# Four graph layers on one core: adjacency fetched as bytes from another queue, masks made from byte pairs, five transpose banks in layer 0, other places for the side work

## The chip, the cores and the metric

The kernel runs on one core of one Trainium2 chip. Its time is the device time of one launch in microseconds (us). The kernel before took 5542.12 us, the median of three runs (5539.22, 5542.12 and 5545.42).

## The reference, cut to what matters

Eight graphs (batches) of 2048 nodes with 64 features each go through four attention layers that share one adjacency `adj` of shape (8, 2048, 2048) in int32, whose entries are 0 or 1. Every layer is followed by a residual add and a layer norm.

```python
# layer 0: softmax over the row, rank-one scores
e = leaky_relu(src[:, :, None] + dst[:, None, :], 0.2)
e = where(adj > 0, e, NEG_INF); attention = softmax(e, axis=-1)
h = elu(attention @ Wh + x @ W_res);  x = layernorm(x + layernorm(h) * gamma + beta)
# layer 1: softmax over the column, rank-one scores
coefs = softmax(where(adj > 0, leaky_relu(f1 + f2, 0.01), NEG), axis=1)
x = layernorm(x + elu(coefs @ seq_fts))
# layer 2: four heads, scores = q k^T / 8, softmax over the row, mean of the heads
# layer 3: cosine similarity, softmax over the column
x = layernorm(x + softmax(beta * dots / denom + mask, axis=1) @ x)
```

## The kernel before, in words

**Stages.** The batches go in four pairs. For each pair four layers run one after the other: layer 0 (`NODES`, class `Rows` without heads), layer 1 (`LINE`, class `Columns`), layer 2 (`ATTEND`, class `Rows` with four heads) and layer 3 (`COSINE`, class `Columns` with `cosine`). A stage index `k` counts batch and layer: `k % 8` is 0 and 1 for layer 0 of the pair's two batches, 2 and 3 for layer 1, 4 and 5 for layer 2, 6 and 7 for layer 3. A step works on one tile of 128 graph nodes against all 2048: 32 steps in layers 0, 1 and 3 of a pair, 128 in layer 2.

**Queues.** The order on every engine is written out by hand, and engines meet through semaphores alone. An engine takes its instructions in order, so a waiting one holds up all behind it.

**A step of layer 0**, tile `n`. ScalarE (ACT) computes the leaky scores of tile `n+2` into `probs` (L865), copies chunks 1 and 3 of tile `n` out of PSUM (L896) and does the exponential of tile `n+1` (L884). VectorE (DVE) copies chunks 0 and 2 of tile `n` (L1000), makes the mask of tile `n+3` (L305) and adds the mask of tile `n+2` with the row's lowest value (L978). TensorE (PE) transposes tile `n` in four chunks of four 128x128 pieces (L771) and multiplies half of the tile pair before (L785).

**The adjacency.** It is read once per pair, in layer 0. SyncE's queue loads a row of tiles (128 x 2048 int32) with `adj_rows` (L291) into one of two buffers of `adj_in`; the load of row `n` waits until the mask of row `n-2` is made (`adj_used`). `make_mask` (L305) turns it into bytes, which as an 8-bit float are 0 for an edge and 123 for none, and these stay in `mask` for all four layers. Layer 3 uses `adj_in` again for its scaled features and for a diagonal matrix of norms, so the first two rows of the next pair wait for layer 3's side work (`side_made`) and for the masks of its first batch to be read (`c_edges`).

**PSUM** has eight banks of 512 floats. Layers 0 and 2 take the banks 4, 5 and 6 in turn for transposed chunks (`T0`, `TURN = 3`): a chunk's transposes wait until the chunk three places earlier has been copied out. Layer 2 holds its scores in banks 0 to 3. Layer 0 has none, and there the side work takes banks 0 and 1, and banks 2 and 3 lie idle. Layer 1 builds its masked scores in banks 0 to 3; its first items are written by PE (`lead`, L1119) after the last transposes of layer 0 and ahead of layer 0's last product.

**Side work.** While a stage runs, the engines also finish the stage before (ELU, residual, layer norm: `finish_vector`, `finish_scalar`) and prepare the operands of the next one (`prepare_tensor`, then `prepare_out` on DVE or ACT: L367 to L394). Tables say at which half step (slot) each piece stands in the order: `FINISH_SLOTS`, `UNIT_SLOTS`, with two slots to a step, and `UNITS_BY_ACT` says which units ACT copies out. DVE has the others.

Of the kernel before, what the change touches and what calls it, by code (L numbers as in the profile page):

```python
# [8 lines left out]
I32 = mybir.dt.int32  # L9
ALU = mybir.AluOpType  # L10
# [4 lines left out]
BANK = 512  # L15
# [12 lines left out]
def build(nc, x, adj, w0, w0_t, a0, gamma, beta, w1, w1_t, b1, a1, ba1, a2, ba2,  # L28
# [10 lines left out]
    with ctx:  # L39
# [55 lines left out]
        probs_t = turned[:, :, :, :].rearrange("p s a b -> p (s a b)").rearrange("p (s n) -> p s n", s=GROUP)  # L95
        diag = adj_in[:, 1, :].bitcast(F32)
# [13 lines left out]
        S0, T0, O0, C0 = 0, N, N + 3 * BANK, N  # L110
        PAIRS = (0, 2 * BANK)
        SIDE = (6 * BANK, 7 * BANK)
        TURN = 3
# [102 lines left out]
        def finished_before(k):  # L216
# [23 lines left out]
        )  # L240
        UNITS_BY_ACT = ((0, 2, 4, 6), (0, 2, 4, 6), (), (), (0,), (), (0, 2, 4, 6), (0, 2, 4, 6))
# [38 lines left out]
        adj_landed = [sem(f"adj_landed{s}") for s in range(2)]  # L280
# [7 lines left out]
        def adj_rows(sp, q, n):  # L288

            rows = adj.rearrange("b (t p) j -> b t p j", p=P)  # L290
            sp.dma_start(adj_in[:, n % 2, :], rows[2 * q + n // T, n % T]).then_inc(adj_landed[n % 2], 16)  # L291
# [10 lines left out]
        def make_mask(dve, q, n):  # L302

            dve.wait_ge(adj_landed[n % 2], (q * T + n // 2 + 1) * 16)
            dve.tensor_scalar(mask[:, n // T, n % T, :], adj_in[:, n % 2, :], 1.0, -NO_EDGE,  # L305
                              ALU.subtract, ALU.mult, saturate=False).then_inc(adj_used, 1)

# [326 lines left out]
        class Rows:  # L634
# [49 lines left out]
            def table(self):  # L684
# [23 lines left out]
                for g, (key, reader) in enumerate(order):  # L708
                    self.at[key] = T0 + (g % TURN) * BANK
                    self.freed[key] = order[g - TURN][1] if g >= TURN else None  # L710

# [351 lines left out]
        class Columns:  # L1063

            def __init__(self, q, cosine):
                self.q, self.cosine = q, cosine
# [26 lines left out]
        def columns_tensor(pe, r):  # L1093
# [53 lines left out]
            def lead(n):  # L1147
                if n == 0:
                    if cosine:
                        pe.wait_ge(r_leaky, r.rows_before * 2)  # L1150
                    for u in (-2, -1):
# [196 lines left out]
        for q in range(B // 2):  # L1348
            layers += [Rows(q, False), Columns(q, False), Rows(q, True), Columns(q, True)]
# [10 lines left out]
        with nc.Block() as block:  # L1360
            @block.sync
            def _(sp):
                for b in range(2):
                    load_nodes(sp, b)
                for n in range(2):
                    adj_rows(sp, 0, n)
                for q in range(B // 2):
                    k = q * PAIR
                    for n in range(2, 2 * T):
                        if q > 0 and n == 6:  # L1370
                            sp.wait_ge(finished, finished_before(k - 1) + 2)
                            load_nodes(sp, 2 * q + 1)
                        if q > 0 and n == 12:
                            store_nodes(sp, k - 1)
                        sp.wait_ge(adj_used, q * (2 * T) + n - 1)
                        adj_rows(sp, q, n)
                    k = q * PAIR + 6
                    if 2 * q + 2 < B:
                        sp.wait_ge(finished, finished_before(k) + 2)
                        load_nodes(sp, 2 * q + 2)  # L1380
                        sp.wait_ge(adj_used, (q + 1) * (2 * T))
                        sp.wait_ge(side_made, made_by_unit[k + 1, 7])
                        sp.wait_ge(c_edges, (q + 1) * (8 * T) - 2 * T)
                        for n in range(2):
# [66 lines left out]
```

## Time and profile before

| | |
|---|---|
| median of three runs | 5542.12 us |
| the profiled execution: its own time / its span | 5532.2 us / 5530.4 us |
| PE busy | 5062.0 us (92%) |
| ACT busy | 4632.6 us (84%) |
| DVE busy | 4204.1 us (76%) |
| GpSimd (POOL) busy | 24.1 us |
| adjacency loads | 128 of 1024 KB, median 4.8 us from issue to landing |
| masks made (L305) | 128, 1218 ns each |

Busy time is a sum over stages of different make: the shares of the whole say little about one stage, so the rows below are taken stage by stage. PE's busy time includes matmuls that are pipelined. The "idle before" of a group of instructions is time in which its engine stood still right ahead of it, with the instruction that ended the wait.

### The profile page before, as it was taken

To read this page: it belongs to the slowest core of one execution; us is meant where nothing else is said; L and a number is where in the kernel's file an instruction comes from. 1 tells how busy PE (TensorE), PEld (TensorE's weight loads), DVE (VectorE), ACT (ScalarE), POOL (GpSimd) and SP (SyncE) were. 2 spreads that over 40 slices of the span, in tenths; PEclk is the share of its full clock that TensorE was granted. 3 is DMA by queue.
4 is the path that set the end of the run, shared out by engine and by line. 5 is a ranking of instruction groups with operands and counts; after the bars stand their busy time and mean duration, and the time that the engine had idled before them with its cause. 6 is when DMAs were issued, how large, how long until landed. Compare 5 with 4: busy or idle time off the path is not lost. (4 is left out here: it accounts for less than half of the span.)

```text
span 5530.4 us, 89943 instructions
## 1 busy us (share of the span) xinstructions
PE 5062.0 (92%) x36012; PEld 2975.8 (54%) x36012; DVE 4204.1 (76%) x7013; ACT 4632.6 (84%) x4919; POOL 24.1 (0%) x16
## 2 busy tenths in 40 slices
PE   6789999998878999999877899999987789999997
PEld 5545666654544666665354466665535446656543
DVE  6887778776888877877588877787769887777765
ACT  6888888889887888888987888888898788888888
POOL 0000000000000000000000000000000000000000
PEclk9989999999999999999998999999999999999999
DMA  4300000000420000000051000000005100000000
GB/s 151 107 1 1 1 1 1 1 1 24 153 84 1 1 1 1 1 1 1 24 175 62 1 1 1 1 1 1 1 27 188 47 1 1 1 1 1 1 1 8
DMA packets 55390, 149.16 MB, mean 27 GB/s; under 512 B 38208, under 2 KB 38592, under 8 KB 38592
## 3 DMA queue, kind: packets, MB, share of 16 engines
q1 hardware_dynamic: 54976, 143.41, 7.6%
q8 instruction: 288, 4.72, 0.4%
q14 instruction: 126, 1.03, 0.1%
HBM read 139.20 MB, written 4.19 MB: 26 GB/s over the span
## 5 line engine op out<-in xcount | busy, mean ns | idle before, releaser
L1000 DVE COPY turned<-ps 128x512 f32<-128x512 f32 x1792 | 1139.7, 685 | 677.1 <-PE ps L771 675.0
L771 PE MATMUL ps<-ident,probs 128*128 128x128 f32 x10240 | 1315.9, 281 | 189.0 <-DVE turned L1000 91.0
L771 PEld LDWEIGHTS ps<-ident,probs 128*128 128x128 f32 x10240 | 1107.1, 141 | 687.3 <-issue 391.8
L875 ACT ACTIVATE probs<-ps,head_bias 128x1024 f32<-128x1024 f32 x1024 | 1138.0, 1112 | 332.0 <-PE ps L745 322.1
L884 ACT ACTIVATE probs<-probs,lowest 128x2048 f32<-128x2048 f32 x640 | 1284.1, 2006 | 4.3 <-DVE lowest L978 4.3
L785 PE MATMUL ps<-turned,nodes 128*64 128x256 f32 x10240 | 1261.2, 389 | 0.0
L745 PE MATMUL ps<-feat_t,query 64*128 64x512 f32 x4096 | 1027.5, 613 | 4.2 <-DVE lowest L1270 2.8
L785 PEld LDWEIGHTS ps<-turned,nodes 128*64 128x64 f32 x10240 | 687.7, 138 | 395.3 <-issue 118.9
L988 DVE CUSTOM_DVE_ANT_0 probs<-probs,mask,lowest 128x1024 f32<-128x1024 f32 x512 | 657.8, 1285 | 76.4 <-DVE lowest L988 3.0
L896 ACT ACTIVATE turned<-ps 128x512 f32<-128x512 f32 x768 | 452.7, 602 | 213.5 <-PE ps L771 213.4
L988 DVE CUSTOM_DVE_ANT_0 probs<-probs,mask 128x1024 f32<-128x1024 f32 x512 | 622.5, 1216 | 5.3 <-ACT probs L875 5.3
L745 PEld LDWEIGHTS ps<-feat_t,query 64*128 64x128 f32 x4096 | 372.3, 187 | 434.0 <-issue 412.8
L1133 PE MATMUL ps<-turned,v_norm 128*64 128x512 f32 x2048 | 531.5, 643 | 44.8 <-DVE v_norm L1257 31.8
L1211 ACT ACTIVATE turned<-turned,lowest 128x2048 f32<-128x2048 f32 x256 | 509.1, 1989 | 6.2 <-DVE lowest L1270 5.3
L1288 DVE CUSTOM_DVE_ANT_0 turned<-ps,probs 128x1024 f32<-128x1024 f32 x128 | 156.7, 1224 | 239.4 <-ACT probs L1207 166.3
L1187 ACT ACTIVATE turned<-query,row_bias 128x2048 f32<-128x2048 f32 x128 | 254.8, 1994 | 52.8 <-PE ps L1133 52.7
L978 DVE CUSTOM_DVE_ANT_0 probs<-probs,mask 128x2048 f32<-128x2048 f32 x128 | 292.6, 2286 | 4.9 <-ACT probs L865 3.5
L1204 ACT ACTIVATE probs<-query,cos_cols,norms 128x2048 f32<-128x2048 f32 x128 | 266.3, 2080 | 0.0
L1133 PEld LDWEIGHTS ps<-turned,v_norm 128*64 128x64 f32 x2048 | 131.6, 143 | 245.2 <-issue 183.2
L865 ACT ACTIVATE probs<-query,row_bias 128x2048 f32<-128x2048 f32 x128 | 256.7, 2009 | 4.0 <-DVE lowest L1288 2.2
L1207 ACT ACTIVATE probs<-probs 128x2048 f32<-128x2048 f32 x128 | 244.5, 1910 | 4.1
L1119 PE MATMUL ps<-ident_b,mask 128*128 128x128 fp8e5 x2048 | 159.3, 229 | 68.1 <-DVE lowest L1270 67.5
(145 smaller groups left out, 3877.2 us busy)
## 6 DMA issues: line engine op xcount, KB each, us to landing
adj_in<-in_adj SPq DMA_DIRECT2D x128, 1024.0 KB, 4.8
nodes<-in_x SPq DMA_DIRECT2D x8, 512.0 KB, 4.2
out<-tmp_a SPq DMA_DIRECT2D x8, 512.0 KB, 3.8
wv_sb<-in_wv SPq DMA_DIRECT2D x2, 64.0 KB, 2.2
probs<-in_wq_t SPq DMA_DIRECT2D x2, 64.0 KB, 2.5
probs<-in_wk_t SPq DMA_DIRECT2D x2, 64.0 KB, 2.4
probs<-in_bv SPq DMA_DIRECT2D x1, 128.0 KB, 3.0
w_sb<-in_w SPq DMA_DIRECT2D x2, 32.0 KB, 2.0
```

What stands on the lines that cost most here:

```text
L745: mm = pe.matmul(ps[:, S0 + col:S0 + col + BANK], query[rows, head % 2, t * P:(t + 1) * P], feat_t[rows, s, col:col + BANK], start=True, s ...
L771: mm = pe.transpose(ps[:, at + u * P:at + (u + 1) * P], probs[:, r.slot(n), j * P:(j + 1) * P], ident[:])
L785: mm = pe.matmul(ps[half:half + D, O0:O0 + 2 * P], nodes[:, s, j, :], turned[:, p % 2, j, :], start=(j < 2), stop=(j >= T - 2))
L875: act.activation(probs[:, r.slot(n), cols], ps[:, S0 + hf * HALF:S0 + (hf + 1) * HALF], ACT.Prelu, bias=head_bias[:, s, t, head:head + 1], ...
L884: act.activation(probs[:, r.slot(n), :], probs[:, r.slot(n), :], ACT.Exp, bias=lowest[:, n % SLOTS, 1:2], scale=-1.0, accum_out=denom[:, t ...
L896: act.activation(turned[:, p % 2, j0:j0 + size, (n % 2) * P:(n % 2 + 1) * P], ps[:, at:at + size * P].rearrange("p (a b) -> p a b", a=size ...
L978: dve.tensor_tensor_reduce(row, row, mask[:, s, t, :], GROW, HIGHEST, ALU.add, ALU.min, lowest[:, n % SLOTS, 1:2]).then_inc(r_masked, 2)
L988: dve.tensor_tensor_reduce(row, row, mask[:, s, t, hf * HALF:(hf + 1) * HALF], GROW, first, ALU.add, ALU.min, lowest[:, n % SLOTS, hf:hf + ...
L1000: dve.tensor_copy(turned[:, p % 2, j0:j0 + size, (n % 2) * P:(n % 2 + 1) * P], ps[:, at:at + size * P].rearrange("p (a b) -> p a b", a=siz ...
L1133: mm = pe.matmul(ps[up * D:(up + 1) * D, C0 + bank * BANK:C0 + (bank + 1) * BANK], v_norm[:, n % GROUP, :], probs_t[:, n % GROUP, q * BANK ...
L1204: act.activation(dst, query[:, s, :], ACT.Ln, bias=cos_cols[:, 1:2], scale=norms[:, s, t:t + 1]).then_inc(c_ln, 1)
L1211: act.activation(probs_t[:, n % GROUP, :], probs_t[:, n % GROUP, :], ACT.Exp, bias=lowest[:, n % 2, 2:3] if cosine else lowest[:, n % 2, 1:2],
```

## The change: what it does

1. **Loads.** `edge_rows` replaces `adj_rows`. GpSimd's queue issues the load, its destination is uint8 (`edge_in`, the same memory as `adj_in`, seen as bytes), so the transfer converts int32 to bytes on its way. There are four buffers of 2048 bytes per partition, and row `n` waits for the mask of row `n-4`. SyncE's queue keeps the node loads and the stores, which no longer stand between adjacency loads. The first four rows of the next pair stand behind the two norm instructions of `norms_pool` and behind the same three waits as before.
2. **Masks.** `make_mask` sees two neighbouring bytes as one 16-bit number, subtracts 257 and multiplies by -123: 1024 elements of 16 bits instead of 2048.
3. **Transpose banks.** Layer 0 takes banks 2 to 6 in turn, layer 2 banks 4 to 6 as before. Since layer 1's first items write banks 2 and 3, `lead` of layer 1 now waits until all four chunks of layer 0's last tile are copied out.
4. **Side places.** `FINISH_SLOTS`, `UNIT_SLOTS` and `UNITS_BY_ACT` have other numbers. In layer 3 ACT has no units left; in layer 0's second batch it has one more (unit 1), and in layer 2 another one.

```diff
+        edge_in = adj_in[:, :, :].bitcast(U8)
-        TURN = 3
+        TURN_BANKS = {False: tuple(i * BANK for i in range(2, 7)), True: tuple(i * BANK for i in range(4, 7))}
...
         FINISH_SLOTS = (
             (0, 1, 1, 2, 2, 3, 4),
-            (7, 8, 8, 9, 10, 11, 12, 13, 14, 15, 16, 17, 18, 19, 20),
-            (3, 4, 5, 6, 7, 8, 9, 10, 11, 12, 13, 14, 15, 15, 15),
+            (8, 9, 9, 10, 11, 12, 13, 14, 15, 16, 17, 19, 20, 21, 22),
+            (3, 3, 4, 4, 5, 6, 7, 8, 10, 12, 12, 14, 14, 15, 15),
...
-        UNITS_BY_ACT = ((0, 2, 4, 6), (0, 2, 4, 6), (), (), (0,), (), (0, 2, 4, 6), (0, 2, 4, 6))
+        UNITS_BY_ACT = ((0, 2, 4, 6), (0, 1, 2, 4, 6), (), (), (), (7,), (), ())
...
-        adj_landed = [sem(f"adj_landed{s}") for s in range(2)]
+        adj_landed = [sem(f"adj_landed{s}") for s in range(4)]
...
-            sp.dma_start(adj_in[:, n % 2, :], rows[2 * q + n // T, n % T]).then_inc(adj_landed[n % 2], 16)
+        def edge_slot(n):
+            return edge_in[:, n % 2, n // 2 % 2 * N:(n // 2 % 2 + 1) * N]
+        def edge_rows(pool, q, n):
+            pool.dma_start(edge_slot(n), rows[2 * q + n // T, n % T]).then_inc(adj_landed[n % 4], 16)
...
-            dve.wait_ge(adj_landed[n % 2], (q * T + n // 2 + 1) * 16)
-            dve.tensor_scalar(mask[:, n // T, n % T, :], adj_in[:, n % 2, :], 1.0, -NO_EDGE,
+            dve.wait_ge(adj_landed[n % 4], (q * T // 2 + n // 4 + 1) * 16)
+            dve.tensor_scalar(mask[:, n // T, n % T, :].bitcast(U16), edge_slot(n).bitcast(U16), 257.0, -NO_EDGE,
                               ALU.subtract, ALU.mult, saturate=False).then_inc(adj_used, 1)
...
-                    self.at[key] = T0 + (g % TURN) * BANK
-                    self.freed[key] = order[g - TURN][1] if g >= TURN else None
+                    self.at[key] = TURN_BANKS[self.heads][g % len(TURN_BANKS[self.heads])]
+                    back = g - len(TURN_BANKS[self.heads])
+                    self.freed[key] = order[back][1] if back >= 0 else None
...
                     if cosine:
                         pe.wait_ge(r_leaky, r.rows_before * 2)
+                    else:
+                        for c in range(4):
+                            pe.wait_ge(*r.rows.evacuated(2 * T - 1, c))
...
+                for n in range(4):
+                    edge_rows(pool, 0, n)
                 for q in range(B // 2):
+                    for n in range(4, 2 * T):
+                        pool.wait_ge(adj_used, q * (2 * T) + n - 3)
+                        edge_rows(pool, q, n)
                     for k in (q * PAIR + 6, q * PAIR + 7):
                         norms_pool(pool, k)
+                    if 2 * q + 2 < B:
+                        pool.wait_ge(adj_used, (q + 1) * (2 * T))
+                        pool.wait_ge(side_made, made_by_unit[q * PAIR + 7, 7])
+                        pool.wait_ge(c_edges, (q + 1) * (8 * T) - 2 * T)
+                        for n in range(4):
+                            edge_rows(pool, q + 1, n)
```

Line numbers of the changed kernel are larger by 2 to 10. The first place in the order is DVE in layer 0, second batch of the second pair, where it finishes the first batch: `tmp_a` is the layer norm in work, `root` its scale, L475 to L482 are gamma, beta and the residual. Before:

```order
L423 SCALAR_TENSOR_TENSOR root<-stat_a 128x16
L425 TENSOR_TENSOR root<-root,stat_b 128x16
L427 SCALAR_TENSOR_TENSOR root<-root,stat_a 128x16
L429 TENSOR_TENSOR tmp_a<-tmp_a,root 128x1024
L475 TENSOR_TENSOR tmp_a<-tmp_a,gamma_row 128x1024
L478 TENSOR_TENSOR tmp_a<-tmp_a,beta_row 128x1024
L1000 COPY turned<-ps 128x4x128 x2
L305 TENSOR_SCALAR mask<-adj_in 128x2048
L978 ISA probs,lowest<-probs,mask 128x2048
L978 ISA lowest 128x1
L482 TENSOR_TENSOR tmp_a<-nodes,tmp_a 128x1024
L411 TENSOR_REDUCE stat_a<-tmp_a 128x16
```

The same place in the changed kernel (L480, L483, L487 are gamma, beta and residual):

```order
L428 SCALAR_TENSOR_TENSOR root<-stat_a 128x16
L430 TENSOR_TENSOR root<-root,stat_b 128x16
L432 SCALAR_TENSOR_TENSOR root<-root,stat_a 128x16
L434 TENSOR_TENSOR tmp_a<-tmp_a,root 128x1024
L1006 COPY turned<-ps 128x4x128 x2
L311 TENSOR_SCALAR mask<-adj_in 128x1024
L984 ISA probs,lowest<-probs,mask 128x2048
L984 ISA lowest 128x1
L480 TENSOR_TENSOR tmp_a<-tmp_a,gamma_row 128x1024
L483 TENSOR_TENSOR tmp_a<-tmp_a,beta_row 128x1024
L487 TENSOR_TENSOR tmp_a<-nodes,tmp_a 128x1024
L1006 COPY turned<-ps 128x4x128 x2
```

Gamma and beta moved from the step of the scale to the next one, and the residual joined them; the mask (L305, now L311) has half the elements.

The second place is ACT in layer 3, first batch of the first pair, where the second batch's operands are prepared: L1204, L1207 and L1211 are the step's own three passes, L367 and L371 the side units. Before:

```order
L1204 ACTIVATE probs<-query,cos_cols,norms 128x2048
L1207 ACTIVATE probs<-probs 128x2048
L367 ACTIVATE probs<-ps,beta_scale 128x512
L371 ACTIVATE feat_t<-ps 128x512
L1211 ACTIVATE turned,denom<-turned,lowest 128x2048
L1204 ACTIVATE probs<-query,cos_cols,norms 128x2048
L1207 ACTIVATE probs<-probs 128x2048
```

Now:

```order
L1214 ACTIVATE probs<-query,cos_cols,norms 128x2048
L1217 ACTIVATE probs<-probs 128x2048
L1221 ACTIVATE turned,denom<-turned,lowest 128x2048
L1214 ACTIVATE probs<-query,cos_cols,norms 128x2048
L1217 ACTIVATE probs<-probs 128x2048
```

The side units are gone from ACT; DVE has them.

The third place is PE at the seam from layer 0 to layer 1 of the first pair: the last transposes (L771, now L777), layer 1's first items (L1119, now L1126) and layer 0's last product (L785, now L791). Before:

```order
L771 MATMUL ps<-ident,probs 128x128 [waits r_evac_act]
L771 MATMUL ps<-ident,probs 128x128 x3
L771 MATMUL ps<-ident,probs 128x128 [waits r_evac_dve]
L771 MATMUL ps<-ident,probs 128x128 x3
L1119 MATMUL ps<-ident_b,mask 128x128 [waits side_dve]
L1119 MATMUL ps<-ident_b,mask 128x128 x15
L785 MATMUL ps<-turned,nodes 64x256 [waits r_prod_out,r_evac_dve,r_evac_act]
L785 MATMUL ps<-turned,nodes 64x256 x15
L1119 MATMUL ps<-ident_b,mask 128x128 [waits c_used]
```

Now:

```order
L777 MATMUL ps<-ident,probs 128x128 [waits r_evac_act]
L777 MATMUL ps<-ident,probs 128x128 x3
L777 MATMUL ps<-ident,probs 128x128 [waits r_evac_dve]
L777 MATMUL ps<-ident,probs 128x128 x3
L1126 MATMUL ps<-ident_b,mask 128x128 [waits r_evac_act,side_dve,r_evac_dve]
L1126 MATMUL ps<-ident_b,mask 128x128 x15
L791 MATMUL ps<-turned,nodes 64x256 [waits r_prod_out,r_evac_dve,r_evac_act]
L791 MATMUL ps<-turned,nodes 64x256 x15
L1126 MATMUL ps<-ident_b,mask 128x128 [waits c_used]
```

The order is the same, but the first items also wait for the copies of ACT and DVE (`r_evac_act`, `r_evac_dve`), for which only the product behind them waited before.

## Rows read from the trace of the kernel before

**Rows 1.** Windows: one pair's stages, layers 0, 1, 2, 3.

```profile
core 0: us, PE busy (x) PEld busy (x) DVE busy (x) ACT busy (x) POOL busy (x), PEclk, DMA share, GB/s
1408.40:1623.10 214.70, 164.28 (x1259) 113.13 (x1259) 189.51 (x240) 176.02 (x199) 0.00 (x0) 0.94 0.44 152
1623.10:1785.50 162.40, 132.17 (x1011) 68.16 (x1008) 130.22 (x256) 133.66 (x110) 0.00 (x0) 0.91 0.00 1
1785.50:2576.50 791.00, 784.13 (x5491) 476.47 (x5490) 606.07 (x990) 652.36 (x776) 2.90 (x1) 1.00 0.00 1
2576.50:2777.10 200.60, 180.90 (x1242) 82.73 (x1239) 124.61 (x266) 195.18 (x145) 2.90 (x1) 0.97 0.05 17
```

**Rows 2.** Windows: layer 0 of the first pair; of the four pairs, their sum.

```profile
47.90:254.60 206.70, 161.70 (x1255) 115.61 (x1255) 181.20 (x223) 172.91 (x194) 0.00 (x0) 0.93 0.43 153
...
sum 850.70, PE 654.48 PEld 454.94 DVE 749.70 ACT 701.00 POOL 0.00; mean PE 163.62 PEld 113.74 DVE 187.42 ACT 175.25 POOL 0.00
```

**Rows 3.** Windows: layer 0 of the second pair cut into four stretches.

```profile
1412.40:1443.00 30.60, 14.50 (x70) 9.65 (x68) 25.55 (x34) 18.17 (x21) 0.00 (x0) 0.78 0.53 185
1443.00:1537.00 94.00, 83.03 (x680) 57.93 (x676) 87.70 (x102) 90.78 (x102) 0.00 (x0) 0.99 0.57 198
1537.00:1600.00 63.00, 42.81 (x332) 28.90 (x332) 56.59 (x71) 47.09 (x56) 0.00 (x0) 0.92 0.37 131
1600.00:1623.10 23.10, 21.56 (x177) 15.71 (x174) 15.95 (x28) 16.25 (x21) 0.00 (x0) 1.00 0.01 2
```

**Rows 4.** Waits in that layer 0: in all, times, longest (us).

```profile
PE ps L771 <- DVE turned L1000: 25.0, 10, 5.8
ACT turned L896 <- PE ps L771: 22.0, 19, 4.7
```

**Rows 5.** Groups by line, DVE, whole run (busy us, mean ns, idle before).

```profile
L305 DVE TENSOR_SCALAR mask<-adj_in 128x2048 uint8<-128x2048 int32 x128 | 155.9, 1218 | 0.2
...
L467 DVE TENSOR_SCALAR tmp_a<-mixed 128x1024 f32<-128x1024 f32 x8 | 5.5, 694 | 0.3
```

**Rows 6.** Windows: L305 alone in the four stretches of rows 3.

```profile
core 0: us, DVE busy (x), PEclk, DMA share, GB/s
1412.40:1443.00 30.60, 5.68 (x5) 0.78 0.53 185
1443.00:1537.00 94.00, 21.12 (x18) 0.99 0.57 198
1537.00:1600.00 63.00, 9.74 (x8) 0.92 0.37 131
1600.00:1623.10 23.10, 1.22 (x1) 1.00 0.01 2
```

**Rows 7.** Groups by line, ACT's side units in one layer 3.

```profile
L371 ACT ACTIVATE query<-ps 128x512 f32<-128x512 f32 x4 | 2.4, 588 | 2.8 <-PE ps L354 2.8
L371 ACT ACTIVATE feat_t<-ps 128x512 f32<-128x512 f32 x4 | 2.3, 583 | 0.0
L367 ACT ACTIVATE probs<-ps,beta_scale 128x512 f32<-128x512 f32 x2 | 1.3, 670 | 0.0
```

**Rows 8.** Timeline, PE at the seam from layer 0 to 1.

```profile
1620.71 2.10 PE L771 MATMUL ps<-ident,probs 128*128 128x128 f32 x16
1622.64 1.06 PE L1119 MATMUL ps<-ident_b,mask 128*128 128x128 fp8e5 x16
1623.63 3.67 PE L785 MATMUL ps<-turned,nodes 128*64 128x256 f32 x32
```

**Rows 9.** Timeline, ACT at the same seam and in layer 1 after it.

```profile
1623.34 3.88 ACT L1187 ACTIVATE turned<-query,row_bias 128x2048 f32<-128x2048 f32 x2
1627.35 0.38 ACT L905 ACTIVATE folded_in<-ps 128x256 f32<-128x256 f32 x1
...
1669.88 1.06 ACT L435 ACTIVATE tmp_b<-tmp_a 128x1024 f32<-128x1024 f32 x1 [7.60 <-DVE tmp_a L415]
```

**Rows 10.** DMA issues: count, KB each, median us to landing.

```profile
adj_in<-in_adj SPq DMA_DIRECT2D x128, 1024.0 KB, 4.8
nodes<-in_x SPq DMA_DIRECT2D x8, 512.0 KB, 4.2
```

More of the change, by code:

```diff
@@ L9 @@
 I32 = mybir.dt.int32
+U16 = mybir.dt.uint16
 ALU = mybir.AluOpType
@@ L108, in build @@
         ps = ctx.enter_context(nc.psum_tensor("ps", [P, 8 * BANK], F32))
-        S0, T0, O0, C0 = 0, N, N + 3 * BANK, N
+        S0, O0, C0 = 0, N + 3 * BANK, N
         PAIRS = (0, 2 * BANK)
         SIDE = (6 * BANK, 7 * BANK)
-        TURN = 3
+        TURN_BANKS = {False: tuple(i * BANK for i in range(2, 7)), True: tuple(i * BANK for i in range(4, 7))}
         landed = sem("landed")
@@ L286, in build @@
         diag_made = sem("diag_made")
-        def adj_rows(sp, q, n):
+        def edge_slot(n):
+            return edge_in[:, n % 2, n // 2 % 2 * N:(n // 2 % 2 + 1) * N]
+        def edge_rows(pool, q, n):
             rows = adj.rearrange("b (t p) j -> b t p j", p=P)
-            sp.dma_start(adj_in[:, n % 2, :], rows[2 * q + n // T, n % T]).then_inc(adj_landed[n % 2], 16)
+            pool.dma_start(edge_slot(n), rows[2 * q + n // T, n % T]).then_inc(adj_landed[n % 4], 16)
         def load_nodes(sp, b):
@@ L1063, in build, with __init__ @@
         class Columns:
-            def __init__(self, q, cosine):
-                self.q, self.cosine = q, cosine
+            def __init__(self, rows, cosine):
+                q = rows.q
+                self.rows, self.q, self.cosine = rows, q, cosine
                 self.k0 = q * PAIR + (6 if cosine else 2)
@@ L1348, in build @@
         for q in range(B // 2):
-            layers += [Rows(q, False), Columns(q, False), Rows(q, True), Columns(q, True)]
+            for heads in (False, True):
+                rows = Rows(q, heads)
+                layers += [rows, Columns(rows, heads)]
         def in_turn(eng, rows, columns):
@@ L1364, in _ @@
                     load_nodes(sp, b)
-                for n in range(2):
-                    adj_rows(sp, 0, n)
                 for q in range(B // 2):
                     k = q * PAIR
[L1369 to L1376, printed above, removed]
+                    if q > 0:
+                        sp.wait_ge(finished, finished_before(k - 1) + 2)
+                        load_nodes(sp, 2 * q + 1)
+                        store_nodes(sp, k - 1)
                     k = q * PAIR + 6
@@ L1380, in _ @@
                         load_nodes(sp, 2 * q + 2)
[L1381 to L1384, printed above, removed]
-                            adj_rows(sp, q + 1, n)
                     store_nodes(sp, k)
```

18 rows, old and new, of tables (FINISH_SLOTS, UNIT_SLOTS) are left out of this document.

## The prediction

> **What bounds the kernel now.** I read the page first, then cut the second pair at the first instruction of each layer, because the page's shares average over four different stages. In the windows of one pair [rows 1] the reader is to see that each layer has its own limit. Layer 2 (791.0 us) has PE busy for 784.1: nothing on ACT or DVE moves it. Layer 3 (200.6 us) has ACT busy for 195.2 and DVE for 124.6: ACT is the bound and DVE has room. In layer 1 (162.4 us) PE, ACT and DVE all have about 130, so it is bound by the engines waiting for each other. Layer 0 (214.7 us) has DVE at 189.5 and ACT at 176.0, with 25 and 39 us idle. The change works on layer 0, on the side work of layer 3, and on the seam from 0 to 1.
>
> Layer 0 is not of one piece either [rows 3]. In the stretch from 1443 to 1537 ACT has 90.8 of 94.0 us: there a faster DVE gives at most 3.2 us. In the first 30.6 us (finishing the pair before) and from 1537 to 1600 (finishing the first batch) DVE has 25.6 and 56.6 us and ACT waits. In the last 23.1 us PE has 21.6. The waits say how DVE passes its lateness on [rows 4]: PE waits 25.0 us for DVE's copies out of the three transpose banks, and ACT 22.0 us for PE's transposes.
>
> **Masks from byte pairs.** 32 masks of 1218 ns stand in each layer 0. A DVE operation with one source in SBUF and half the elements, though of 32 bits, took 694 ns [rows 5]. The two differ by 524 ns for 1024 elements, 0.51 ns each, with 0.17 us fixed. The new mask has 1024 elements of 16 bits: at the same rate per element 0.69 us, at twice that rate 0.17 + 0.26 = 0.43, and no better than 1.22 if 16-bit arithmetic had no fast way. I take 0.55, between the first two, so 0.67 us less per mask; the ends give 0.53 and 0.79, and the worst end 0.
>
> The rows show the same pace per element for 32-bit numbers in both operations. The Trainium skill, "VectorE: DVE Perf Modes", section "Mode 4×_2P — both tricks at once", states that a one-source operation on 16-bit data within SBUF gets four elements per cycle; by that the mask would be at the 0.43 end (an estimate) and layer 0 would gain about 1.6 us more per stage in its DVE-bound stretches. No trace here shows that mode.
>
> What this is worth is not 32 x 0.67. By stretch, with the masks counted there [rows 6]:
> - Start: 5 x 0.67 = 3.4 us on DVE's path, and 0.5 for the transposes that no longer wait: 3.9.
> - Middle: ACT is the bound; of its 3.2 idle us I take 2.
> - Finishing stretch: 8 x 0.67 = 5.4. Here the moved steps help too: the finishing runs one slot later and ends two slots later, so a part of it falls into steps in which ACT would otherwise be the bound: 1.5. Together 6.9.
> - End: PE is the bound and one mask is left: 0.5.
>
> That is 13.3 us for a layer 0 of 214.7 us, and three of the four are of that length: the first takes 206.7 and the four together 850.7 [rows 2]. The first has no finishing of a pair before; for its start I take 1.5, so 1.5 + 2 + 6.9 + 0.5 = 10.9. **Layer 0: 3 x 13.3 + 10.9 = 50.8 us.** What is late next is ACT: its own 176 us stay, plus 0.6 for the unit it gets. Below, masks at 0.69 without help from banks or places give 5 x 0.53 + 8 x 0.53 = 6.9 a stage, 28 in all. Above, ACT's 39 us of idle time shrink to what no bank or mask reaches (about 12: the drain at the end and waits for DVE's chains), 27 a stage and 100 in all.
>
> **Five transpose banks.** They remove the wait of PE for DVE [rows 4], 25.0 us per stage. I cost most of that at nothing: where DVE is the bound, PE runs ahead and then waits for the next exponential, which waits for DVE's mask addition. It is in the 0.5 and 2 above, and the upper end has all of it.
>
> **Side units off ACT in layer 3.** ACT loses the ten instructions of its side units, 2.4 + 2.3 + 1.3 = 6.0 us per pair [rows 7]; in the last pair no next pair is prepared and it is 1.3 + half of 4.7 = 3.7. ACT's side of layer 3 is nearly without gaps, so this is on the path. DVE takes them with 76 us of room. What hides their cost is that room; where a copy on DVE waits for PE, the step's own products queue behind it, and then some comes back. I take 85%: **3 x 5.1 + 3.1 = 18.4 us**, with ends of 8 (half comes back) and 23.
>
> **The seam.** PE's first items of layer 1 took 1.06 us between the last transposes and the product, and lay beside the copies that the product waits for [rows 8]. Now they wait for these copies too, and the product behind them, then ACT's copy of it (L905) and the pass behind that come 1.06 us later; before, ACT reached that copy just as it was ready [rows 9]. That is -1.06 per pair. Against it, in layer 1 ACT waits 7.6 us at one place for DVE's chain of gamma, beta, residual and mean [rows 9]; the new slots start that finishing earlier and put the scale's multiply (1.2 us) and its three small steps (0.5 us) two slots ahead. I take +1.6. **Layer 1: 4 x (1.6 - 1.06) = 2 us**, with ends of -8 and +12.
>
> **Loads on GpSimd's queue.** I cost them at nothing, on this ground: in the middle stretch the DMA engines are 57% busy at 198 GB/s [rows 3], so a 1.049 MB row costs 0.57 x 1.049 / 0.198 = 3.0 us of all engines, and a step there lasts 94 / 18 = 5.2 us. A row has four steps to land in instead of two. No row shows a converting load or one from GpSimd's queue. Bounds per row: 3.0 us if conversion is free; if it goes at the pace of the node loads, which need 4.2 us for half the bytes [rows 10], 8.4. I take a value under 5.2, nearer to the first, since the read side has the same rows of 8 KB; cover gone, it costs what the first rival says. GpSimd's two norm instructions stand ahead of the next pair's first rows, but they are due early in layer 3 and those rows late in it. SyncE's loads and stores only get free of the adjacency waits.
>
> **The sum.** 50.8 + 18.4 + 2 = 71 us. The profiled execution took 5532.2 us (span 5530.4) and would take 5461; the median of the runs is 10 us higher than it, so I predict 5542 - 71 = **5471**. Own range: below 28 + 8 - 8 = 28 us, 5514; above 100 + 23 + 12 = 135, 5407.
>
> **The rivals.**
>
> *The load is the bound (slower).* If a converted row costs more than 214.7 / 32 = 6.7 us, 2.2 times today's 3.0, layer 0 is longer than before. Four rows lie ready, 28 come at the pace of the load: at three times, 28 x 9.0 + 4 x 6.3 = 277 us, 62 more than 214.7 and 70 more than 206.7. 3 x 62 + 70 - 20 for the rest is 236 more: about 5780. At 8.4 us per row it is about 5710, at 2 times (6.0) no loss. For it: nothing in the trace shows that conversion is cheap, and four rows in flight help latency but not rate. Against it: the bytes written are a quarter, and 43% of the DMA time is free even in the densest stretch.
>
> *GpSimd and DVE in each other's way.* Issuing a load could keep GpSimd busy in a way that holds up DVE's masks, one load per mask. If each of 32 masks lost 1 us, DVE would have 189.5 - 21 + 32 = 200 us, more than before, and layer 0 would gain nothing; layer 3's 18 us stay: about 5524. For it: the next load is issued just when a mask has ended, and DVE is the bound in half of the stage. Against: one short mask per step of over 5 us.
>
> This case has no GpSimd load in its trace. The Trainium skill, "SBUF — State Buffer", section "Who interferes with whom", states that a DVE operation in a two-port mode and GpSimd lock each other out of a shared port pair, and that the writing of descriptors for GpSimd's loads falls under it. By that rule this rival would be real in kind; the mask would be the one such operation in most steps.
>
> *The waits form again.* ACT has 176 of 214.7 us of its own, in an order that is not changed. If the stretch-wise coupling, not DVE's length, is what counts, layer 0 gains only the middle's 3 us per stage, 12 in all; with layer 3's 18 and -4 at the seam it is 26: about 5516.
>
> **How the numbers follow.** The forecast has 0.66, the load as bound 0.15, GpSimd against DVE 0.08, the waits 0.11. The range reaches from the forecast's upper gain over the second and third rival, 5405 to 5535, and leaves out the load-bound case and a little below; the forecast's own is 5407 to 5514. About 0.2%, 11 us, is what a measurement here tells from no change. Faster by more: forecast 0.66, waits 0.10, GpSimd 0.04, together 0.80. Within: 0.05, from the last two. Slower: 0.15.
>
> **What would show it.** In the profile after: masks of 0.43 to 0.69 us; layer 0 at about 201 us with ACT over 87% busy; L771 hardly waiting for DVE's copies; layer 3 at about 195.5 with no side units on ACT; layer 2 at 791 still; the seam's product about 1 us after the last copy. Wrong would be: masks that wait for DMA (the load is the bound), masks with idle time ahead of them that no DMA ended, or times well over 0.69 (the port), or a layer 0 over 210 us with short masks (the waits).

## The result, and the profile after

The changed kernel takes 5414.37 us (median of 4 runs, 5411.53 to 5415.52) against 5542.97 for the kernel before on the same chip (5539.22 to 5545.42): a ratio of 0.9768, with a 95% interval of 0.9751 to 0.9785. The profiled execution took 5411.53 us, with a span of 5409.7, 120.7 less than the span before. The profiled execution before was 10.8 us below the median of its kernel and this one 2.8, so times taken from the two traces make the gain some 8 us smaller than the medians do.

The windows of the second pair, cut at the same instructions as [rows 1], show layers 0, 1, 2 and 3:

```profile
core 0: us, PE busy (x) PEld busy (x) DVE busy (x) ACT busy (x) POOL busy (x), PEclk, DMA share, GB/s
1375.50:1571.10 195.60, 159.38 (x1259) 115.74 (x1258) 163.40 (x239) 174.96 (x200) 15.05 (x28) 0.93 0.47 44
1571.10:1724.30 153.20, 127.52 (x1016) 66.89 (x1016) 129.11 (x257) 133.85 (x110) 0.00 (x0) 0.92 0.00 1
1724.30:2517.20 792.90, 786.38 (x5491) 477.68 (x5490) 606.14 (x990) 651.76 (x776) 2.93 (x1) 0.99 0.00 1
2517.20:2713.40 196.20, 180.96 (x1234) 83.72 (x1232) 130.75 (x276) 190.21 (x135) 5.09 (x5) 0.97 0.08 12
```

Layer 0 went from 214.7 to 195.6 us, layer 1 from 162.4 to 153.2, layer 3 from 200.6 to 196.2, and layer 2 from 791.0 to 792.9. In layer 0 DVE lost 26 of its 189.5 us; ACT has the same 175 us as before, now in a stage that is 19 us shorter. Layer 1 is the surprise: ACT and DVE have the same work there (PE is busy 4.7 us less, at about the same number of instructions), and it is 9 us shorter all the same.

Layer 0 in the four stretches of [rows 3], cut at the same exponentials:

```profile
1379.50:1407.80 28.30, 13.77 (x66) 10.07 (x68) 21.57 (x35) 18.17 (x21) 2.16 (x4) 0.73 0.62 70
1407.80:1498.00 90.20, 80.73 (x680) 58.33 (x676) 74.92 (x104) 89.94 (x102) 9.67 (x18) 0.99 0.61 55
1498.00:1547.20 49.20, 38.81 (x296) 28.48 (x296) 46.00 (x64) 46.09 (x55) 2.69 (x5) 0.90 0.36 32
1547.20:1571.10 23.90, 22.93 (x204) 17.22 (x200) 17.49 (x29) 17.05 (x23) 0.00 (x0) 1.00 0.01 2
```

They changed by -2.3, -3.8, -13.8 and +0.8 us. Most of the gain lies in the third, where the first batch is finished. In the second ACT is busy for 89.94 of 90.20 us, so nothing is left there for another engine to give.

The waits in that layer 0 (in all, times, longest, in us), which answer to [rows 4]:

```profile
PE ps L777 <- ACT probs L890: 29.7, 20, 8.3
ACT turned L902 <- PE ps L777: 9.6, 8, 4.3
PEld ps L777 <- DVE turned L1006: 0.9, 2, 0.7
```

PE waited 25.0 us for DVE's copies, and now hardly at all. It waits for ACT's exponentials instead (18.2 us before), and ACT's waits for the transposes fell from 22.0 to 9.6 us.

The masks and loads, by line over the whole run (busy us, mean ns | idle before); then the queue (packets, MB, its share of 16 engines) and the issues (KB each, us to landing), which answer to [rows 5, 10]:

```profile
L297 POOL DMA_DIRECT2D adj_in<-in_adj x128 | 68.6, 537 | 1027.4 <-DVE mask L311 840.5 <-PE ps L1126 147.7 <-POOLq L134 31.7
L311 DVE TENSOR_SCALAR mask<-adj_in 128x1024 uint16<-128x1024 uint16 x128 | 53.5, 418 | 0.0
...
q0 software_dynamic: 18432, 33.56, 7.2%
...
adj_in<-in_adj POOLq DMA_DIRECT2D x128, 256.0 KB, 5.1
```

A mask takes 418 ns and never waits. GpSimd waits for the masks (840.5 us), not the masks for a load. One step of the middle stretch shows the order (from the timeline):

```profile
1417.21 0.42 DVE L311 TENSOR_SCALAR mask<-adj_in 128x1024 uint16<-128x1024 uint16 x1
1417.54 2.28 DVE L984 CUSTOM_DVE_ANT_0 probs<-probs,mask 128x2048 f32<-128x2048 f32 x1
1417.92 0.54 POOL L297 DMA_DIRECT2D adj_in<-in_adj  x1 [4.27 <-DVE mask L311]
```

The load is issued 0.29 us after the mask that it waits for has ended, beside DVE's mask addition (L984). None of the 128 masks in the trace overlaps an issue on GpSimd.

### The profile page after: what moved, and what is told of

It is laid out like the page before. It is cut to its first block and busy times, and to the rows that moved or that the text cites. A ratio compares the mean times of both kernels' runs of the same rounds, so it can differ in the third digit from the quotient of the medians.

```text
span 5409.7 us, 89943 instructions
## 1 busy us (share of the span) xinstructions
PE 5029.6 (93%) x36012; PEld 2985.2 (55%) x36012; DVE 4120.7 (76%) x7049; ACT 4605.9 (85%) x4883; POOL 92.8 (2%) x144
## 5 line engine op out<-in xcount | busy, mean ns | idle before, releaser
L777 PEld LDWEIGHTS ps<-ident,probs 128*128 128x128 f32 x10240 | 1123.0, 143 | 621.3 <-issue 389.4
L777 PE MATMUL ps<-ident,probs 128*128 128x128 f32 x10240 | 1309.3, 282 | 137.5 <-ACT probs L890 125.6
L791 PE MATMUL ps<-turned,nodes 128*64 128x256 f32 x10240 | 1251.5, 387 | 2.5 <-ACT folded_in L911 2.5
L791 PEld LDWEIGHTS ps<-turned,nodes 128*64 128x64 f32 x10240 | 684.5, 137 | 392.6 <-issue 114.9
L1221 ACT ACTIVATE turned<-turned,lowest 128x2048 f32<-128x2048 f32 x256 | 509.1, 1988 | 20.7 <-DVE lowest L1304 13.9
L984 DVE CUSTOM_DVE_ANT_0 probs<-probs,mask 128x2048 f32<-128x2048 f32 x128 | 292.6, 2286 | 7.5 <-ACT probs L871 6.5
L1126 PE MATMUL ps<-ident_b,mask 128*128 128x128 fp8e5 x2048 | 155.2, 227 | 84.9 <-DVE lowest L1280 80.2
```

The lines of the kernel that those rows point to most:

```text
L777: mm = pe.transpose(ps[:, at + u * P:at + (u + 1) * P], probs[:, r.slot(n), j * P:(j + 1) * P], ident[:])
L791: mm = pe.matmul(ps[half:half + D, O0:O0 + 2 * P], nodes[:, s, j, :], turned[:, p % 2, j, :], start=(j < 2), stop=(j >= T - 2))
L1221: act.activation(probs_t[:, n % GROUP, :], probs_t[:, n % GROUP, :], ACT.Exp, bias=lowest[:, n % 2, 2:3] if cosine else lowest[:, n % 2, 1:2],
```

## The experiments

Two theories went in. Theory A: DVE's shorter masks made most of layer 0, the banks little, and the tables of side places made layers 1 and 3. Theory B: the banks made most of layer 0. Further theories are named with their runs. The table gives each kernel's time, and each layer's time summed over the four pairs, cut in the trace at ACT's first instruction of each layer (the last one ends with DVE's last instruction). A ratio is to the kernel before as it ran beside that kernel, with medians of 5537.41 to 5547.23 us; the layers are those of one profiled execution. Such an execution need not be the median one: that of bytes_only took 5511.19 us, of six between 5509.40 and 5531.97, and that of early_units, 5430.85 us, was the longest of four, the others being at 5420.88 to 5422.12.

| kernel | median us | ratio to before, 95% | layer 0 | 1 | 2 | 3 |
|---|---|---|---|---|---|---|
| before | 5542.97 | | 850.7 | 648.0 | 3162.1 | 817.3 |
| changed | 5414.37 | 0.9768 (0.9751 to 0.9785) | 777.5 | 611.5 | 3168.4 | 800.3 |
| bytes_only | 5518.54 | 0.9960 (0.9942 to 0.9978) | 830.4 | 643.2 | 3166.0 | 817.8 |
| banks_only | 5542.33 | 0.9998 (0.9987 to 1.0008) | 836.4 | 656.6 | 3179.1 | 818.5 |
| tables_only | 5476.06 | 0.9878 (0.9861 to 0.9896) | 841.9 | 612.7 | 3171.8 | 800.6 |
| bytes_banks | 5503.00 | 0.9932 (0.9917 to 0.9947) | 808.9 | 650.3 | 3167.4 | 818.2 |
| after_three | 5450.99 | 0.9840 (0.9826 to 0.9855) | 816.8 | 610.1 | 3168.2 | 799.8 |
| after_oldfin1 | 5432.12 | 0.9798 (0.9783 to 0.9812) | 792.2 | 614.9 | 3170.8 | 800.2 |
| after_act3 | 5428.98 | 0.9790 (0.9776 to 0.9805) | 775.8 | 615.0 | 3171.9 | 814.2 |
| fin2_only | 5529.68 | 0.9984 (0.9975 to 0.9994) | 855.5 | 627.6 | 3178.4 | 819.7 |
| fin2_units | 5504.44 | 0.9935 (0.9917 to 0.9953) | 853.6 | 609.7 | 3170.2 | 816.4 |
| early_units | 5421.52 | 0.9792 (0.9777 to 0.9807) | 780.9 | 622.5 | 3172.0 | 800.6 |
| seam_free | 5409.77 | 0.9765 (0.9751 to 0.9780) | 777.8 | 609.0 | 3169.8 | 800.5 |
| late_fin0 | 5409.71 | 0.9755 (0.9739 to 0.9772) | 774.9 | 610.6 | 3168.2 | 800.5 |

**The three parts, each alone, and two together.** The parts of the diff of the changed kernel, put on the kernel before:

```diff
 # bytes_only: parts 1 and 2 (loads and masks)
+            pool.dma_start(edge_slot(n), rows[2 * q + n // T, n % T]).then_inc(adj_landed[n % 4], 16)
+            dve.tensor_scalar(mask[:, n // T, n % T, :].bitcast(U16), edge_slot(n).bitcast(U16), 257.0, -NO_EDGE,
 # banks_only: part 3 (banks, and the wait at the seam)
+        TURN_BANKS = {False: tuple(i * BANK for i in range(2, 7)), True: tuple(i * BANK for i in range(4, 7))}
 # tables_only: part 4 (FINISH_SLOTS, UNIT_SLOTS, UNITS_BY_ACT)
 # bytes_banks: parts 1, 2 and 3
```

> The kernel before with the byte loads on GpSimd's queue and the short masks alone; three banks and the old side places stay. Theory A (the short masks free DVE, which bounds half of layer 0): layer 0 falls from 214.7 to about 203 us per pair, layers 1, 2 and 3 stay at 162.4, 791 and 200.6: 5542 - 45 = about 5497 us. Theory B (the banks are what held layer 0): layer 0 stays above 209, about 5525 us.

> The kernel before with five transpose banks in layer 0 and the added wait at the seam alone; int32 loads, long masks and old side places stay. Theory A: DVE's 189.5 us per layer 0 remain, so it stays within 5 us of 214.7 and layer 1 gets 1 us longer: about 5530 to 5542 us. Theory B: PE's 25 us of waits for DVE's copies go and layer 0 falls to about 200: about 5490 us.

> The kernel before with the new side places alone (the three tables). Theory A: layer 3 falls by about 4.5 us per pair to 196, and layer 1 by about 9 to 153, since both come from the places; layer 0 stays within 5 us of 214.7: about 5542 - 18 - 36 = 5490 us. Rival: layer 1's gain comes from the shorter layer 0 ahead of it (less work left over at the seam), then layer 1 stays at 161 and the time is about 5525.

> The changed kernel with the old side places. Theory A: layer 0 at about 201 us (masks 12, banks 2 of the 19 us), layer 1 at 163.5 with the seam's wait, layer 3 at 200.6: about 5495 us. Theory B: layer 0 at 196, as in the changed kernel: about 5475 us. If the places are what layer 0 gained from, it stays above 205.

By what was expected of each: bytes_only came out as its Theory B had it (208.8 us of layer 0 in pair 2, and not the 203 of Theory A). banks_only has Theory A's time, and its layer 0 is 208.4, 214.6 and 208.4 us in pairs 2 to 4, the middle one at a granted clock of 0.90, the others at 0.93. tables_only is Theory A in layers 1 and 3, and its time is below the 5490 of that theory. bytes_banks, at 203.9 us in pair 2, lies between its Theory A (201) and the 205 that would have spoken for the places.

In layer 0 the parts alone are worth 20.3, 14.3 and 8.8 us, 43.4 in sum; together they are worth 73.2. Neither theory had that. The sizes hang on single executions, but the ratios of the whole runs say the same: the product of the three parts' is 0.984, and even the product of the lower ends of their intervals, 0.979, lies above the changed kernel's interval. The waits of PE in layer 0 of the second pair point to the reason. Those of bytes_only:

```profile
PE ps L776 <- ACT probs L889: 21.1, 17, 2.8
PE ps L776 <- DVE turned L1005: 18.1, 8, 4.1
```

and of banks_only:

```profile
PE ps L772 <- ACT probs L885: 35.7, 19, 10.3
PE ps L772 <- DVE turned L1001: 1.7, 1, 1.7
```

Shorter masks alone leave PE 18.1 of its 25.0 us of waiting for DVE's copies. Banks alone take that wait away, but then DVE still has 188.0 us of work in a layer of 208.4. On the whole run banks_only shows no gain: layers 1 and 2 were 8.6 and 17.0 us longer in it, layer 2 with the code of the kernel before. Layers 1 and 3 came near their new lengths only with the tables, as Theory A had it. No run has banks and places beside the long masks.

**The banks, taken out of the changed kernel.**

```diff
-                    self.at[key] = TURN_BANKS[self.heads][g % len(TURN_BANKS[self.heads])]
+                    self.at[key] = T0 + (g % TURN) * BANK
-                    else:
-                        for c in range(4):
-                            pe.wait_ge(*r.rows.evacuated(2 * T - 1, c))
```

> The changed kernel with three transpose banks in layer 0 again, and without the wait at the seam. Theory A (the banks are worth little beside the long masks, but much once masks are short and the side places use the room, as bytes with banks gained 21.5 us more in layer 0 than bytes alone): layer 0 about 201 us per pair instead of 195.6, layer 1 about 1 us shorter, the whole 5414 + 21 - 4 = about 5431. Theory B (in the changed kernel ACT is the bound of layer 0, and the places alone took the slack): layer 0 stays at 195.6 and the whole is 5410.

More than its Theory A: layer 0 is 39.3 us longer over four pairs, about 207 instead of 195.6 in pair 2, and the whole is 20 us above the 5431 expected. Its finishing stretch (1513.2 to 1569.2) takes 56.0 us instead of 49.2. From the timeline, PE and then ACT in this stretch (start, us, ..., idle before and what ended it):

```profile
1526.36 1.11 PE L776 MATMUL ps<-ident,probs 128*128 128x128 f32 x4 [2.82 <-DVE turned L1005]
1546.71 0.66 PE L776 MATMUL ps<-ident,probs 128*128 128x128 f32 x4 [2.54 <-DVE turned L1005]
...
1527.52 0.60 ACT L901 ACTIVATE turned<-ps 128x512 f32<-128x512 f32 x1 [3.42 <-PE ps L776]
1547.40 0.60 ACT L901 ACTIVATE turned<-ps 128x512 f32<-128x512 f32 x1 [2.17 <-PE ps L776]
```

This is the coupling: PE, ACT and DVE hold each other up through the banks. With three banks the transposes of a tile's fourth chunk (x4) need the bank of its first, and wait for DVE's copy of it, which stands behind DVE's finishing work. ACT's copy of the fourth chunk waits for those transposes, and ACT's next exponential behind it. The waits of the stretch in all:

```profile
PE ps L776 <- DVE turned L1005: 12.4, 8, 2.8
ACT turned L901 <- PE ps L776: 8.4, 6, 3.4
```

With five banks the same stretch of the changed kernel has on PE:

```profile
1505.47 3.32 PE L777 MATMUL ps<-ident,probs 128*128 128x128 f32 x16 [2.81 <-ACT probs L890]
1517.53 2.76 PE L777 MATMUL ps<-ident,probs 128*128 128x128 f32 x16 [2.22 <-ACT probs L890]
```

All 16 transposes of a tile run as one, in seven of the stretch's eight tiles (one waits 0.42 us for DVE's copy), and DVE may be late with its copies.

**The finishing of the first batch.**

```diff
-            (8, 9, 9, 10, 11, 12, 13, 14, 15, 16, 17, 19, 20, 21, 22),
+            (7, 8, 8, 9, 10, 11, 12, 13, 14, 15, 16, 17, 18, 19, 20),
```

> The changed kernel with the row of FINISH_SLOTS for layer 0's second batch as before (finishing of the first batch one slot earlier at its start, two at its end). Theory A (ending the finishing later spreads DVE's work into steps in which ACT is the bound): layer 0 about 201 us per pair instead of 195.6, half of the 8.3 us that lie between the kernel with bytes and banks alone and the changed one, the whole 5414 + 21 = about 5435. Theory B (the units' places made those 8.3 us, since they stand beside the finishing on DVE): layer 0 up to 197, the whole up to 5420.

Layer 0 is 14.7 us longer, near Theory A's half at 199.4 in pairs 2 and 3, not 201. ACT's wait for DVE's chain in the finishing stretch is 4.0 us, and 0.5 in the changed kernel:

```profile
ACT tmp_b L440 <- DVE tmp_a L420: 4.0, 2, 2.5
```

From bytes_banks to the changed kernel layer 0 loses 31.4 us; this row accounts for 14.7 of it. No run shows how the rest divides among the other places.

**Layer 1.** One row of the finishing alone, and then with the two rows of units that stand in layer 1, on the kernel before:

```diff
 # fin2_only
-            (3, 4, 5, 6, 7, 8, 9, 10, 11, 12, 13, 14, 15, 15, 15),
+            (3, 3, 4, 4, 5, 6, 7, 8, 10, 12, 12, 14, 14, 15, 15),
 # fin2_units: and also
-            (17, 18, 19, 20, 21, 22, 23, 24, 25, 25, 26, 29),
-            (14, 15, 16, 17, 19, 20, 21, 22, 23),
+            (17, 18, 19, 20, 22, 23, 24, 25, 26, 27, 29, 32),
+            (14, 15, 17, 18, 20, 21, 22, 23, 24),
```

> The kernel before with one row of FINISH_SLOTS alone, the third, which places the finishing of layer 0's last batch within layer 1. Theory A (the wait of ACT for DVE's chain is what held layer 1, and this row takes it away): layer 1 about 153.5 us per pair instead of 162.4, all else as before, 5543 - 35 = about 5508. Theory B (the places of layer 1's side units did it): layer 1 stays between 160 and 163, the whole 5535 to 5543. Theory C (both rows together): 157 to 159, about 5525.

> The kernel before with the third row of FINISH_SLOTS and the third and fourth rows of UNIT_SLOTS of the changed kernel: all new places that stand in layer 1, and nothing else. Theory A (the finishing and the side units stand on the same engines, and the 157 us of the finishing row alone become the 153.6 us of all tables by the units): layer 1 about 153.6 us per pair, the whole 5543 - 35 = about 5508 less what layer 2's clock adds. Theory B (the last 3.4 us came from what layer 0's new places leave undone at the seam): 157 us, about 5525.

The windows of layer 1 of the second pair, fin2_only and then fin2_units:

```profile
1620.20:1777.00 156.80, 128.11 (x1008) 66.73 (x1005) 129.70 (x256) 133.64 (x111) 0.00 (x0) 0.92 0.00 1
```

```profile
1613.10:1765.60 152.50, 126.22 (x1009) 66.10 (x1006) 129.25 (x256) 133.78 (x111) 0.00 (x0) 0.92 0.00 1
```

162.4 became 156.8 by the finishing and 152.5 by the units' places, with nearly the same work on every engine. Over four pairs that is 20.4 and 17.9 us: the first run's Theory C and the second's Theory A. The waits of ACT in these windows show what went (in all, times, longest, in us), of the kernel before, of fin2_only and of fin2_units:

```profile
ACT turned L1187 <- PE ps L1133: 13.1, 7, 6.6
ACT tmp_b L435 <- DVE tmp_a L415: 8.7, 3, 7.6
```

```profile
ACT turned L1187 <- PE ps L1133: 14.6, 8, 4.9
ACT tmp_b L435 <- DVE tmp_a L415: 2.8, 2, 2.2
```

```profile
ACT turned L1187 <- PE ps L1133: 9.8, 7, 4.2
ACT tmp_b L435 <- DVE tmp_a L415: 2.8, 2, 2.2
```

The finishing row took 5.9 us of the wait at the square (L435), and the layer lost 5.6; the units' rows took 4.8 us of the waits for PE's products (L1133), and the layer lost 4.3. Of fin2_units' 38.3 us, 8.1 went in layer 2, which it doesn't touch (below). fin2_only's 20.4 hardly show in its time, as its layers 0 and 2 came out 4.8 and 16.3 us longer.

**Layer 3.**

```diff
-        UNITS_BY_ACT = ((0, 2, 4, 6), (0, 1, 2, 4, 6), (), (), (), (7,), (), ())
+        UNITS_BY_ACT = ((0, 2, 4, 6), (0, 1, 2, 4, 6), (), (), (), (7,), (0, 2, 4, 6), (0, 2, 4, 6))
```

> The changed kernel with the side units of layer 3 on ACT again as before, at the new places. Theory A (ACT bounds layer 3, and units taken off it come back almost whole): layer 3 about 200.5 us per pair instead of 196.2, the last 215 instead of 212, the whole 5414 + 16 = about 5430. Theory B (the new places of the finishing and of the units in layer 3 gave its 4.4 us): layer 3 stays near 196 to 197.5, the whole 5414 to 5419.

Theory A, nearly: the units on ACT cost 13.9 us over four pairs of the 17.0 that layer 3 gained, which leaves 3.1 to the new places. Its layer 3 of the second pair:

```profile
2523.20:2723.00 199.80, 183.34 (x1240) 84.27 (x1238) 124.52 (x269) 194.98 (x145) 5.09 (x5) 0.96 0.08 11
```

ACT has ten instructions and 4.8 us more than in the changed kernel, and the stage is 3.6 us longer.

**Three tries to better it.** In the changed kernel ACT waits 4.34 us for layer 0's last transposes, which stand behind 3.78 us of small side products (L344) on PE, and 5.90 us for DVE's chain at its start; PE's first items of layer 1 hold up the product at the seam.

```diff
 # early_units
-            (23, 23, 24, 24, 25, 25, 28, 28, 29, 29, 30, 30),
+            (23, 23, 24, 24, 25, 25, 26, 26, 26, 27, 27, 27),
 # seam_free
-                    self.at[key] = TURN_BANKS[self.heads][g % len(TURN_BANKS[self.heads])]
+                    self.at[key] = TURN_BANKS[self.heads][(g + (not self.heads)) % len(TURN_BANKS[self.heads])]
-                        for c in range(4):
-                            pe.wait_ge(*r.rows.evacuated(2 * T - 1, c))
+                        pe.wait_ge(*r.rows.evacuated(2 * T - 1, 0))
 # late_fin0: seam_free, and
-            (0, 1, 1, 2, 2, 3, 4),
+            (0, 1, 1, 3, 3, 4, 5),
```

> The changed kernel with the last six side units of layer 0's second batch two to three slots earlier (slots 26, 26, 26, 27, 27, 27 instead of 28, 28, 29, 29, 30, 30). Theory A (PE's 3.8 us of small side products ahead of the last transposes are on the path, since ACT waits 4.34 us for these transposes): layer 0 about 192 us per pair, the whole 5414 - 15 = about 5399. Theory B (PE holds up the transposes of the step to which they are moved by as much): 195.6 as it is, about 5414; where ACT or DVE then miss their place, up to 198 and 5424.

> The changed kernel with its five banks turned by one, so that of the last tile only chunk 0 lies in a bank that layer 1's first items write; they wait for that copy alone. Theory A (the wait at the seam put the product and ACT's copy behind it about 1 us later and that is on the path): the seam's product starts about 1 us earlier, layer 1 about 1 us shorter per pair, the whole 5414 - 4 = about 5410. Theory B (layer 1's first steps have other slack there): the product earlier, layer 1 as long as before, 5414.

> The kernel with the five banks turned by one, and with four steps of the finishing of the pair before one slot later in layer 0 (0, 1, 1, 3, 3, 4, 5 instead of 0, 1, 1, 2, 2, 3, 4). Theory A (ACT's wait of 5.90 us for DVE's chain at the start of layer 0 is on the path, and ACT does the next tile's scores meanwhile): the wait falls to about 3 us, layer 0 of pairs 2 to 4 about 2.5 us shorter, the whole 5410 - 8 = about 5402. Theory B (DVE bounds this start, so what ACT gains there it waits for at DVE's next mask addition): layer 0 as long, about 5410.

early_units is Theory B: ACT's wait is broken into several at other places (2.87 and 1.21 us the longest of them), and layer 0 is 1.1 us longer in the second pair. Layer 1 is 11 us longer over four pairs in this execution, the long one of the four; no run gives the reason. The median is 7 us above the changed kernel's, and the intervals overlap.

```profile
1564.96 0.69 ACT L381 ACTIVATE query<-ps,line_bias 128x512 f32<-128x512 f32 x1 [1.21 <-PE ps L338]
1574.45 0.60 ACT L902 ACTIVATE turned<-ps 128x512 f32<-128x512 f32 x1 [2.87 <-PE ps L777]
```

late_fin0 is Theory B too: ACT no longer waits at the squares, but 3.93 us one tile later. Its layer 0 is 2.9 us shorter than seam_free's over four pairs, layer 1 is 1.6 longer, and the time is the same.

```profile
1403.26 1.05 ACT L440 ACTIVATE tmp_b<-tmp_a 128x1024 f32<-128x1024 f32 x1
1408.23 0.21 ACT L443 ACTIVATE stat_a<-stat_b 128x16 f32<-128x16 f32 x1 [3.93 <-DVE stat_b L425]
```

seam_free takes the wait at the seam away. First ACT's copy of the last product in the changed kernel, then in seam_free:

```profile
1576.54 0.38 ACT L911 ACTIVATE folded_in<-ps 128x256 f32<-128x256 f32 x1 [1.28 <-PE ps L791]
```

```profile
1579.19 0.38 ACT L911 ACTIVATE folded_in<-ps 128x256 f32<-128x256 f32 x1
```

The wait of 1.28 us is gone, and layer 1 is 2.5 us shorter over four pairs, though its pairs differ by as much among themselves (150.9 to 153.6). The whole, at 5409.77, goes the way of Theory A (-4.6 us), but the intervals overlap. Neither this kernel nor late_fin0 is shown to beat the changed one.

## Why the prediction came out as it did

It said 5471, with 71 us gained; 128.6 were (120.7 between the profiled executions). The time lies inside the range and inside the forecast's own 5407 to 5514, near its lower end. That the range held was in part luck: layer 1's gain of 36.5 us lies far outside the ends given for it (-8 and +12), and the sum stayed inside because layer 0 kept away from its upper end of 100. By steps:

- **Masks and loads.** As forecast, at the better ends. 418 ns is the 0.43 end of the mask's bounds, not the 0.55 taken. The Trainium skill, "VectorE: DVE Perf Modes", section "Mode 4×_2P — both tricks at once", gives such an operation four elements per cycle. The trace agrees: 0.43 us was the time at twice the rate per element of the 694 ns operation [rows 5]. A row costs 0.072 x 5409.7 / 128 = 3.04 us of all DMA engines, the 3.0 taken, so the first rival fell. The second did not come about, but not for the reason given against it: no mask ever met an issue on GpSimd, since the issue waits for the mask to end. The masks took 415 to 423 ns, and the mask additions beside the issues (103 of 128) 2285 ns against 2287 for the rest. The Trainium skill, "SBUF — State Buffer", section "Who interferes with whom", has such masks and GpSimd's descriptor writing lock each other out. As the two never overlap in this trace, it neither bears that out nor speaks against it.
- **Layer 0: 50.8 us forecast, 73.2 measured.** The sum was mis-sized in one stretch. Start and middle were forecast at 3.9 and 2 us and gave 2.3 and 3.8; the end was forecast at 0.5 and lost 0.8. The finishing stretch was forecast at 6.9 us, of which "the moved steps help too ... 1.5", and gave 13.8. It is 63.0 us before, 60.5 with bytes alone (cut at the same exponentials), 56.1 with bytes and banks, 56.0 with bytes and tables on three banks, and 49.2 with all: beside the short masks places or banks took some 4.4 us by themselves, and 6.8 or 6.9 where the other was there.
- **Five banks at next to nothing.** This is where the step failed in kind. "Where DVE is the bound, PE runs ahead and then waits for the next exponential" comes near as long as the masks are long (14.3 us by banks_only). With short masks the three banks themselves were the coupling, as the fourth chunk's rows show. In the changed kernel five banks are worth 39.3 us in layer 0. Without banks and places the rival "the waits form again" would have come near: it gave layer 0 12 us, and bytes_only gained 20.3.
- **Layer 1: 2 us forecast, 36.5 measured.** The largest error. The wait of 7.6 us at ACT's square was seen [rows 9], but only 1.6 us of it was counted, as though two slots were worth their own instructions; the longest wait there fell from 7.6 to 2.2 us, and the finishing row alone gave 20.4 us in four pairs. The two rows of units in layer 1 were part of the change and got no term at all; they gave 17.9.
- **The seam.** The mechanism was right: ACT waits 1.28 us at the place named, where 1.06 was forecast. Its price came out lower: without it layer 1 is 0.6 us per pair shorter, less than its pairs differ among themselves.
- **Layer 3: 18.4 forecast, 17.0 measured.** The mechanism was right. The units are worth 13.9 of it by after_act3, so 64% of the 21.7 us that ACT lost (3 x 6.0 + 3.7) came back to the time, not 85%; the new places hid the difference. In the second pair ACT's busy time fell by 5.0 us, not 6.0, and ACT now waits 3.3 us for DVE ahead of its exponentials (L1221), where it waited for nothing before.
- **Layer 2: nothing forecast, 6.3 us lost.** PE's busy time in it rose by 7.7 us over four pairs at the same instructions. The granted clock of the second pair's layer 2 is 0.99 in the window above and 1.00 in [rows 1]. It does not take the change: kernels whose layer 2 is that of before came to between 3166.0 and 3179.1 us as well, and the execution before, with its 3162.1, was 10.8 us below its kernel's median. What places these stretches of lower clock stays open.

## What to carry to other kernels

Where engines meet through few buffers, shorter work, more buffers and other places in the order are not terms of a sum: each takes away one reason for the same wait, and the last one to go brought the largest part of layer 0's gain, be it the places (31.4 us after bytes and banks) or the banks (39.3 after bytes and places). So count a coupling once for the whole change and ask what ends the wait when all parts are in. And where no engine is full in a stage (layer 1: 130 of 162 us on three engines), every row of a table that moves its side work needs a term; the idle time there, some 30 us a pair, was the bound to take, not the length of the moved instructions.

## What the runs showed of the hardware

A load that turns int32 into bytes cost the DMA engines about as much as the plain one: 3.04 us of all 16 per row against 3.0, and it landed in 5.1 us instead of 4.8, with a quarter of the bytes written. PE's granted clock made the same work differ in length, and not in one place: at layer 0's start, after 8.28 us of waiting, 16 transposes took 3.68 us at a granted clock of 0.50 (1.2 GHz), and 1.97 us six microseconds later at 1.00. The tile before them took 3.53 us at 0.53, after a wait of 1.99 us only, so the long wait is not shown to be the cause.

```profile
1403.85 3.68 PE L777 MATMUL ps<-ident,probs 128*128 128x128 f32 x16 [8.28 <-ACT probs L890]
...
1410.23 1.97 PE L777 MATMUL ps<-ident,probs 128*128 128x128 f32 x16
```

The window of the first of them:

```profile
1403.80:1407.50 3.70, 3.65 (x18) 3.33 (x18) 3.49 (x9) 2.68 (x4) 0.00 (x0) 0.50 0.82 95
```

In seam_free the last transposes of the same layer 0 took 3.26 us at 0.57, though PE had worked without a gap just ahead of them.
